# Re-ordering the first thought chain of a fused macaron block: bias products, up product, low weight parts and first gate

### Which function is being tuned?

```python
x_norm = layer_norm(x, in_gamma, in_beta)
thought = x_norm[:, -1, :] @ agg_w + agg_b
for _ in range(K_STEPS):                      # 4
    t = layer_norm(thought, pn_gamma, pn_beta)
    t = gelu(t @ d1_w + d1_b)                 # 256 -> 1024
    thought = thought + (t @ d2_w + d2_b)     # 1024 -> 256
broadcast = (thought @ bc_w + bc_b)[:, None, :]
gate = sigmoid(x @ gate_w + gate_b)
out = x + gate * broadcast
return layer_norm(out, out_gamma, out_beta)
```

### What was edited?

The bias products of the hidden layer (16 one-column products with raw d1_w) are cut in groups and laid between other work of TensorE, the second half now in a PSUM bank of its own. In each of the four steps two of the eight tiles of the up product run ahead of the means. Low weight parts 1 and 2 go from VectorE to GpSimd, and so do the low parts of w_in, in four halves, and the eight output betas, as four pairs. `scale_w_out` moves behind them. ScalarE makes both high parts of w_in and normalises the first pair before its second gelu. The transposes `turn(0, 0..2)` come one step earlier, and gate 0 is laid, product by product, into steps 1 to 3. Small VectorE work is re-ordered.

```diff
 # GpSimd
+            def low(q):
+                pool.wait_ge(w_mid, q + 1)
+                pool.wait_ge(w_left, 2 * (q + 1))
+                pool.tensor_tensor(part(q, 2), w_rest[q], part(q, 1), ALU.subtract).then_inc(w_lo_pool, 1)
+
+            def low_in(t, h):
+                pool.wait_ge(w_in_hi, t + 1)
+                half = slice(h * NI // 2, (h + 1) * NI // 2)
+                pool.tensor_tensor(w_in[:, 1, t, half], raw_in[:, t, half], w_in[:, 0, t, half].bitcast(F32), ALU.subtract).then_inc(w_in_lo, 1)
             inv_root(rs[:, :], vs[:, :], NB).then_inc(rs_done, 1)
+            low(1)
+            low(2)
             thought_rstd(0)
+            ln_rstd(0)
             thought_rstd(1)
-            ln_rstd(0)
+            low_in(0, 0)
             ln_rstd(1)
+            low_in(0, 1)
             thought_rstd(2)
+            low_in(1, 0)
             ln_rstd(2)
+            low_in(1, 1)
             thought_rstd(3)
             ln_rstd(3)
...
+            def pair_beta(g):
+                pair = slice(2 * g, 2 * g + 2)
+                pool.wait_ge(beta_ready, 1)
+                pool.wait_ge(xn_first, 2 * g + 2)
+                pool.tensor_tensor(x_sb[0][:, pair, :], x_sb[0][:, pair, :], bet[:, :].unsqueeze(1).to_broadcast([P, 2, D]), ALU.add)\
+                    .then_inc(xb_first, 1)
...
-            scale_w_out()
+            pair_beta(0)
+            pair_beta(1)
             add_xn(0)
             add_xn(1)
             ln_rstd(OUT1[0])
             ln_rstd(OUT1[1])
+            pair_beta(2)
...
+            pair_beta(3)
             ln_rstd(OUT1[2])
...
+            scale_w_out()
 # ScalarE
             gelu(0)
             in_hi(0)
+            in_hi(1)
+            first_pair(0)
             gelu(1)
-            first_pair(0)
-            in_hi(1)
+            turn(0, 0)
+            halve_affine()
             first_pair(1)
             gelu(2)
-            turn(0, 0)
-            halve_affine()
+            turn(0, 1)
             first_pair(2)
             gelu(3)
-            turn(0, 1)
+            gate(0)
+            turn(0, 2)
 # TensorE
             last_in()
-            bias_of_hidden(0)
+            bias_of_hidden(0, range(0, 2))
+            turn_rows(1)
+            bias_of_hidden(0, range(2, 5))
             thought_agg(0)
-            turn_rows(1)
+            bias_of_hidden(0, range(5, HT))
             first_mean(0)
-            for s in range(STEPS):
-                means(0, s)
-                up(0, s)
-                carried(0, s)
-                if s == 0:
-                    bias_of_hidden(1)
-                if s == 2:
-                    turn(0, 0)
-                if s == 3:
-                    turn(0, 1)
-                down(0, s)
+            bias_of_hidden(1, range(0, 3))
+            up(0, 0, range(0, 2))
+            means(0, 0)
+            up(0, 0, range(2, HT))
+            bias_of_hidden(1, range(3, HT))
+            carried(0, 0)
+            down(0, 0)
+            up(0, 1, range(0, 2))
+            means(0, 1)
+            up(0, 1, range(2, HT))
+            carried(0, 1)
+            turn(0, 0)
+            down(0, 1)
+            gate(0, (0,))
...
+            carried(0, 2)
+            turn(0, 1)
+            down(0, 2)
+            gate(0, (1,))
...
+            carried(0, 3)
+            turn(0, 2)
+            gate(0, (2,))
+            down(0, 3)
...
             spread_bias(0)
-            turn(0, 2)
+            gate(1, (0,))
             spread(0)
-            gate(0)
-            gate(1)
+            gate(1, (1, 2))
             gate(2)
 # VectorE, step 2, and after the chain
             step_shift(2)
+            gate_bias()
             step_sum(2)
...
-            tile_beta(1)
-            tile_beta(2)
-            low_in(0)
-            tile_beta(3)
             gated_1(0)
-            low_in(1)
             gated_1(1)
-            tile_beta(4)
             gated_1(2)
             gated_1(3)
             out_stats(0)
...
-            tile_beta(5)
-            tile_beta(6)
-            tile_beta(7)
```

More of the change, by code:

```diff
@@ L262, in macaron_program @@
         xnT2_ps, xnT2_done, gate2_ps, sg2_done = map(sem, "xnT2_ps xnT2_done gate2_ps sg2_done".split())
-        w_hi, w_left, w_mid, w_lo = map(sem, "w_hi w_left w_mid w_lo".split())
+        w_hi, w_left, w_mid, w_lo, w_lo_pool = map(sem, "w_hi w_left w_mid w_lo w_lo_pool".split())
         centre_done, d2b_done, warm_done = map(sem, "centre_done d2b_done warm_done".split())
@@ L406, in _ @@
             pool.wait_ge(consts_done, 3)
-            pool.wait_ge(vs_done, 1)
+            def low(q):
[6 more added lines that the diff above has]
+                pool.tensor_tensor(w_in[:, 1, t, half], raw_in[:, t, half], w_in[:, 0, t, half].bitcast(F32), ALU.subtract).then_inc(w_in_lo, 1)
             pool.wait_ge(vs_done, 1)
             inv_root(rs[:, :], vs[:, :], NB).then_inc(rs_done, 1)
+            low(1)
+            low(2)
             thought_rstd(0)
+            ln_rstd(0)
             thought_rstd(1)
-            ln_rstd(0)
+            low_in(0, 0)
             ln_rstd(1)
+            low_in(0, 1)
             thought_rstd(2)
+            low_in(1, 0)
             ln_rstd(2)
+            low_in(1, 1)
             thought_rstd(3)
@@ L733, in _ @@
             first_pair(3)
-            turn(0, 2)
-            gate(0)
             gate(1)
+            turn(0, 3)
             gate(2)
@@ L740, in _ @@
             gate(5)
-            turn(0, 3)
             gate(6)
@@ L875, in turn, with gate @@
                 last.then_inc(xnT_ps, 1)
-            def gate(i):
-                if i == 0:
+            def gate(i, parts=(0, 1, 2)):
+                if i == 0 and 0 in parts:
                     pe.wait_ge(ld_gate, all_of(2))
@@ L886, in gate @@
                 dst = bank[(2, 3, 6, 7)[i % 4]][:, 0:D]
[L887 to L892, removed]
+                for t in parts:
+                    if t < KT:
+                        pe.matmul(dst, xnT1[:, t, i * P:(i + 1) * P], w_gate[:, t, :], start=(t == 0), stop=False)
+                if KT in parts:
+                    if i == 0:
+                        pe.wait_ge(ones_r_done, 1)
+                        pe.wait_ge(gate_b_done, 2)
+                    pe.matmul(dst, ones_r[:, :], gate_b_parts[:, :], start=False, stop=True).then_inc(gate_ps, 1)
             def average(at, t, moving):
@@ L939, in first_mean, with bias_of_hidden @@
                 last.then_inc(mean0_ps, 1)
-            def bias_of_hidden(t):
+            def bias_of_hidden(t, tiles):
                 pe.wait_ge(ld_d[t], 16)
                 pe.wait_ge(cols_ready, 1)
-                for m in range(HT):
-                    last = pe.matmul(bank[6][:, t * HT + m:t * HT + m + 1], raw[t][:, m * P:(m + 1) * P], col("pn_beta")[:, t:t + 1],
+                for m in tiles:
+                    last = pe.matmul(bank[6 + t][:, m:m + 1], raw[t][:, m * P:(m + 1) * P], col("pn_beta")[:, t:t + 1],
                                      start=True, stop=True)
-                last.then_inc(c1_ps, 1)
+                if HT - 1 in tiles:
+                    last.then_inc(c1_ps, 1)
             def means(f, s):
@@ L959, in means, with up @@
                 last.then_inc(mean_ps, 1)
-            def up(f, s):
+            def up(f, s, tiles=range(HT)):
                 n = STEPS * f + s
[L964 to L967, removed]
+                if 0 in tiles:
+                    pe.wait_ge(t_lo, n + 1)
+                    if n == 0:
+                        pe.wait_ge(w_lo, 2)
+                        pe.wait_ge(w_lo_pool, 1)
+                        pe.wait_ge(c0_done, 1)
+                        pe.wait_ge(rows_zeroed, 3)
                 width = 4 if n == 0 else 3
-                for m in range(HT):
+                for m in tiles:
                     for c in range(3):
@@ L973, in up @@
                                              start=(c == 0 and t == 0), stop=(c == 2 and t == KT - 1))
-                last.then_inc(h_ps, 1)
+                if HT - 1 in tiles:
+                    last.then_inc(h_ps, 1)
             def carried(f, s):
                 pe.wait_ge(moments_done, STEPS * f + s + 1)
+                if f == 0 and s == 0:
+                    pe.wait_ge(d2b_done, 3)
                 both = bank[5][:, AT_DOWN:AT_DOWN + KT * 3 * NB]
@@ L988, in down @@
                 if n == 0:
-                    pe.wait_ge(w_lo, 8)
+                    pe.wait_ge(w_lo, 4)
+                    pe.wait_ge(w_lo_pool, 2)
                 for m in range(KT):
@@ L1003, in spread @@
             def spread(f):
-                pe.wait_ge(rep_done, NB * (f + 1))
                 for b in range(NB):
+                    pe.wait_ge(rep_done, NB * f + b + 1)
                     for t in range(KT):
@@ L1012, in _ @@
             last_in()
-            bias_of_hidden(0)
+            bias_of_hidden(0, range(0, 2))
+            turn_rows(1)
+            bias_of_hidden(0, range(2, 5))
             thought_agg(0)
```

(80 more changed lines are left out.)

### What does the profiler show before the change?

The page is one execution under the profiler, slowest core; times in us unless marked ns, Lnnn a source line. Parts: engine busy times, 40 slices in busy tenths (PEclk is TensorE's granted clock), DMA queues, the critical chain, the costliest instruction groups (busy, mean ns, idle before and its releaser), DMA issues. The chain is left out here.

```text
span 203.4 us, 4265 instructions
## 1 busy us (share of the span) xinstructions
PE 165.6 (81%) x1537; PEld 135.8 (67%) x1537; DVE 163.0 (80%) x493; ACT 90.9 (45%) x158; POOL 84.3 (41%) x109
## 2 busy tenths in 40 slices
PE   2969357899627998999877799999999999999720
PEld 2959346778516876876663447787697989978610
DVE  1788688796989859999994888876798789847995
ACT  3744244423344358699965643542225203223310
POOL 4103042462563300000099899534742342435580
PEclk9999999999985699999969999999987999999995
DMA  4989400000000000000000000000000000000013
GB/s 150 359 219 331 143 3 3 0 3 0 2 0 0 0 5 0 0 0 0 2 0 5 0 0 0 0 3 0 0 3 2 3 3 5 3 2 26 26 52 103
DMA packets 6769, 7.40 MB, mean 36 GB/s; under 512 B 1591, under 2 KB 6237, under 8 KB 6749
## 3 DMA queue, kind: packets, MB, share of 16 engines
q1 hardware_dynamic: 6452, 6.08, 9.2%
q10 hardware_dynamic: 296, 1.05, 1.5%
HBM read 6.08 MB, written 1.05 MB: 35 GB/s over the span
## 5 line engine op out<-in xcount | busy, mean ns | idle before, releaser
L388 POOL TENSOR_TENSOR rstd<-ve,mhalf 128x2 f32<-128x2 f32 (+1 forms) x24 | 16.8, 700 | 23.6 <-DVE ve L1352 18.0
L1731 DVE SCALAR_TENSOR_TENSOR cv<-seg_ps,conv_w,cv 128x511 f32<-128x511 f32 (+2 forms) x24 | 17.8, 747 | 3.1 <-ACT cv L660 2.6
L388 POOL TENSOR_TENSOR rs<-vs,mhalf 128x2 f32<-128x2 f32 x9 | 7.3, 810 | 27.1 <-DVE vs L1466 23.0
L429 POOL TENSOR_TENSOR seg_mov<-cs_rows,head_of_row 128x1024 fp32r<-128x1024 f32 x2 | 3.8, 1898 | 30.0 <-DVE cs_rows L1755 30.0
L1169 PE MATMUL bank<-w_out,cv 128*128 128x256 f32 x64 | 15.5, 386 | 0.5 <-ACT cv L712 0.5
L1071 PE MATMUL bank<-w_in,xnT 128*128 128x512 f32 x48 | 15.9, 482 | 0.0
L993 PE MATMUL bank<-Hh,w_d 128*128 128x6 bf16 x384 | 11.2, 166 | 5.0 <-DVE Hh L1500 5.0
L993 PEld LDWEIGHTS bank<-Hh,w_d 128*128 128x128 bf16 x384 | 10.6, 100 | 6.4 <-DVE Hh L1500 6.3
L1169 PEld LDWEIGHTS bank<-w_out,cv 128*128 128x128 f32 x64 | 11.5, 190 | 2.2 <-ACT cv L712 1.0
L1058 PE MATMUL seg_ps<-xnT,w_in 128*128 128x512 f32 x48 | 12.7, 404 | 0.1
L1071 PEld LDWEIGHTS bank<-w_in,xnT 128*128 128x128 f32 x48 | 11.1, 240 | 2.6
(11 more groups left out here) (241 smaller groups left out, 482.4 us busy)
## 6 DMA issues: line engine op xcount, KB each, us to landing
E_Sd<-in_L_attn_in_proj_kernel SPq DMA_DIRECT2D x1, 1288.0 KB, 9.8
xc<-in_L_ffn_d_w ACTq DMA_DIRECT2D x2, 512.0 KB, 4.0
xc<-in_L_ffn_d_w SPq DMA_DIRECT2D x2, 512.0 KB, 5.1
x<-in_L_attn_u SPq DMA_DIRECT2D x2, 512.0 KB, 7.0
result<-x SPq DMA_DIRECT2D x8, 128.0 KB, 1.7
w_out<-n_L_attn_out_proj_kernel SPq DMA_DIRECT2D x1, 512.0 KB, 10.7
w_agg<-in_L_ffn_agg_w SPq DMA_DIRECT2D x1, 256.0 KB, 4.9
w_gate<-in_L_ffn_gate_w SPq DMA_DIRECT2D x1, 256.0 KB
```

Of the source, the lines that this page charges most:

```text
L388: return pool.tensor_tensor(dst, src, mhalf[:, 0:1].to_broadcast([P, n]), ALU.pow)
L1731: dve.scalar_tensor_tensor(out=dst, in0=bank[(2, 3, 4)[n % 3]][:, 0:L - k], scalar=conv_w[:, ct, CW - 1 - k:CW - k], in1=dst, op0=ALU.mult ...
```

### What were the times without the change?

| | |
|---|---|
| profiled execution, time | 205.16 us |
| its span | 203.4 us |
| TensorE matmul busy | 165.6 us (81%) |
| VectorE busy | 163.0 us (80%) |
| ScalarE busy | 90.9 us (45%) |
| GpSimd busy | 84.3 us (41%) |
| mean granted TensorE clock, share of full | 0.948 |

### Did it help?

Run time went up by 5.0%.

The kernel became slower: 218.18 us median of 11 runs (214.38 to 219.68) against 207.14 us median of 10 runs of the kernel before (204.89 to 209.53); the ratio is 1.050, with a 95% interval of 1.042 to 1.059. The profiled execution took 220.02 us, 14.9 us more than that of before. Executions of one kernel lie up to 6 us apart, with how far TensorE's granted clock falls late in the run, so whole times are compared lowest with lowest (214.38 with 204.89, +9.5 us) and stages by their landmarks, which lie ahead of those late falls.

What follows compares the result with a forecast made beforehand. TensorE has hardly a gap from the mamba norms on, so the end moves with the mamba stage's start: 1.9 us earlier, plus 0.3 from three betas less later, about 2.2 off 207.2; 205.0 us, 8 in 10 between 202.3 and 207.2.

Steps and rivals of the forecast that it cites:

- VectorE is rid of w_in's low parts and of the betas: Behind the spread, VectorE loses low parts of 1.49 us each, one between the first two gated tiles, and the betas.
- The relief itself: Between first gated tiles and output statistics: less VectorE work, with the first gate ready early, starts the mamba stage 1.9 us earlier.
- The way to the slower side: Thought chain: GpSimd's w_in halves, some 1.6 us each, delay reciprocal roots, holding every step about a microsecond; 209 us.
- Step 0: First step of the thought chain: bias products laid ahead and low parts shared with GpSimd bring the first gelu about 2 us earlier.
- Step 1: given back by ScalarE: Second gelu waits behind two high parts (1.28 us each) and the first pair (1.07), starting near 26.8 where it was 27.26.
- The end of the spread: Where the thought chain's product is spread over the tokens: ends some 0.4 us earlier.
- The first output statistics near 48.9 us: VectorE's first output statistics, behind the gates, start near 48.9 us instead of 50.80, moving the stage 1.9 us.

### Why was the prediction wrong?

The prediction was 205.0 us, between 202.3 and 207.2; the kernel took 218.18.

**The main cause.** While GpSimd runs a large tensor_tensor that reads SBUF (here 256 to 1024 elements per partition), a VectorE instruction with two inputs in SBUF that comes behind it does not finish until it has ended. The change gave GpSimd ten such instructions of 1.2 to 2.8 us. Eight of them lie in the thought chain, the most latency-bound stretch of the kernel, where VectorE runs a closed chain of instructions of 0.2 us, most of them with two SBUF inputs; two lie behind it. With those ten replaced by memsets (which leaves their values out), GpSimd equally busy and every order kept, the first product of in_proj started 9.1 us earlier (64.98 us instead of 74.08). With that work alone added to the kernel before, it started 8.4 us later than before (73.48 instead of 65.04), and the time was 1.046 of the old one. That it is the second SBUF input that waits shows in an instruction with one of its inputs in PSUM: it ran in the middle of a GpSimd tensor_tensor of 1.27 us and took its usual 0.42 us. The holds in the trace add up to about these 9.1 us. From step 1 of the chain on, the second gelu is 1.35 us later than with memsets (28.05 against 26.70), and the holds behind it, each less the 0.16 to 0.18 us that the instruction takes free, are 0.75, 1.25, 0.75, 1.0 and 1.0: 6.1 us to the end of the spread, where the difference is 5.7. Behind it three more follow (the centred output beside a beta, 1.88 us instead of 0.88; the mamba bias beside add_xn, 1.28 instead of 0.15; the next centred output, 1.96 instead of 0.87): 3.2 us. Of these, add_xn was GpSimd's work before the change too, and there the bias went ahead of it.

The medians are 11.0 us apart (218.18 and 207.14), and the first in_proj product starts 9.0 us late. The rest comes behind that product, where the traced execution also has the lower mean clock (0.89 against 0.94); what sets the clock is open.

The Trainium skill states the rule in "SBUF — State Buffer", section "Who interferes with whom": a VectorE instruction with two SBUF inputs contends with a GpSimd instruction that reads SBUF, not with one that only writes it, and whoever is first keeps the other out for its whole length. The traces agree beside the large instructions: held beside a tensor_tensor (1.43 us), free beside memsets (0.18 us), and ended together with the GpSimd instruction to 0.03 us. Beside a small one they don't show it. The reciprocal roots on GpSimd are tensor_tensors too, on 2 elements, and a two-input instruction in the middle of one takes its usual time; the measurement decides. The timeline of the kernel before, both engines:

```profile
25.77 0.69 POOL L388 TENSOR_TENSOR rs<-vs,mhalf 128x2 f32<-128x2 f32 x1 [7.58 <-DVE vs L1466]
...
25.97 0.18 DVE L1473 TENSOR_TENSOR gWm<-gW,moments 128x16 f32<-128x16 f32 x1
```

**"VectorE is rid of w_in's low parts and of the betas": the step that failed.** The prediction took work moved to GpSimd as work gone from VectorE, and priced it by VectorE's rows alone. What it put at nothing, GpSimd's reads holding VectorE, cost 9.1 us at the first in_proj product. The trace of before already had the warning. The second thought chain, late in that kernel, runs beside betas on GpSimd, and there an instruction that takes 0.18 us free takes 0.66 and ends with the beta (170.01 and 169.97):

```profile
169.25 0.72 POOL L403 TENSOR_TENSOR x<-x,bet 128x256 f32<-128x256 f32 x1 [0.86 <-DVE xn L1356]
169.35 0.66 DVE L1500 TENSOR_TENSOR Hh<-Hh 128x16 f32<-128x16 f32 x1
```

It had it from the other side as well: a reciprocal root on GpSimd, 0.69 us elsewhere, took 1.62 beside a VectorE subtraction.

```profile
16.40 1.23 DVE L1367 TENSOR_TENSOR xt<-xc,w_d 128x1024 f32<-128x1024 f32 x1
16.57 1.62 POOL L388 TENSOR_TENSOR rs<-vs,mhalf 128x2 f32<-128x2 f32 x1 [8.87 <-DVE vs L1466]
```

The subtraction ends at 17.63, and the root 0.56 us behind it. These rows were open to the prediction and were not used.

**The relief itself was worth nothing there.** The prediction's gain of 1.9 us at the first output statistics counted on the 1.49 us of w_in's low part leaving VectorE between the first two gated tiles. From the first gated tile to the statistics it takes 3.66 us in the kernel before (47.14 to 50.80). With all of GpSimd's new work back on VectorE and ScalarE's order mended (the second miss, below), the low part still lies in between and it takes 3.67 (44.76 to 48.43); with only ScalarE's order mended, so that GpSimd makes the low parts, 3.75 (50.48 to 54.23). The gates come one per 0.98 us from TensorE and ScalarE, and the low part had only filled VectorE's wait for them. What brought the statistics forward is the first gate, ready before the spread ends: the first gated tile then starts at 44.76 us instead of 47.14.

**The way to the slower side named the wrong victim.** It had GpSimd's halves of w_in's low part run into the reciprocal roots and hold each step by about a microsecond, for 209 us. From step 1 on the roots were on time: in step 1 the root ended at 26.07 us, while the subtraction that VectorE needed beside it was held to 27.61. A hold has about that size, but it falls on VectorE, and from step 1 to step 3 there are one, two and three of them.

**Step 0.** Forecast: first gelu about 2 us earlier, from the bias products laid ahead and the low weight parts shared with GpSimd. It came at 21.37 us (21.58 before); with memsets at 19.42, 2.2 us earlier. Holds of 1.37 and 1.73 us in that step ate the gain. With GpSimd's work back on VectorE it came at 20.33 and 20.67 us, so the bias products and the new orders give about 1 us of the 2.2, and the rest comes from low parts off VectorE, as long as they hold nobody.

**Step 1: given back by ScalarE.** Forecast: second gelu near 26.8 us, behind both high parts and the first pair, since in_proj lands at 23.1. With memsets it started at 26.70, right behind the first pair, and the down product at 27.76 against 27.99 before. Right, and hidden in the changed kernel by the hold.

**The end of the spread, forecast 0.4 us earlier.** It came 5.1 us later in the changed kernel. Without the holds it came 0.6 earlier with memsets (44.89 against 45.46), and 0.2 and 0.7 earlier in the two kernels with the work back on VectorE (45.28 and 44.73). The number fits, but the 0.6 of the memset kernel do not come from the chain: its fourth gelu starts at 38.28 us against 38.20 before, and the spread's products start level and only take less time.

```profile
41.68 3.78 PE L1008 MATMUL bank<-w_bc,th_rep 128*128 128x256 f32 x8
```

```profile
41.70 3.19 PE L1061 MATMUL bank<-w_bc,th_rep 128*128 128x256 f32 x8
```

The first row is of the kernel before, the second of the one with memsets. That the forecast number was met is luck in part.

**"The first output statistics near 48.9 us": a second miss.** The prediction priced the gates on TensorE and did not read ScalarE's order. The change moved ScalarE's evacuation of the fourth transposed pair from behind gate 5 to ahead of gate 2:

```diff
 # ScalarE
             gate(1)
+            turn(0, 3)
             gate(2)
...
             gate(5)
-            turn(0, 3)
             gate(6)
```

TensorE transposes that pair only behind gate 4, so three finished gates waited and VectorE idled 3.49 us. With only that evacuation moved behind gate 4 the statistics started at 54.23 us instead of 56.73, and the first in_proj product 2.5 us earlier. With GpSimd's work back on VectorE as well they started at 48.43, earlier than forecast.

**The sum at the first in_proj product.** The rest of the change, with both causes out, gains 2.4 us (62.67 against 65.04). Taking that gain, the holds 9.1 and the order 2.5, it should start 9.2 us late; it starts 9.0 late. With GpSimd's work back on VectorE the order is worth 3.1 instead of 2.5, so the terms agree to about half a microsecond and not better.

### What carries over to other kernels?

Before work is moved from VectorE to GpSimd, look at what VectorE runs meanwhile: a GpSimd instruction that reads SBUF, here from 256 elements per partition up, costs a chain of small two-input instructions up to its own whole length, however short they are. Ask also whether VectorE waits in that stretch anyway, for then nothing is gained by the move. A trace shows the hold as a tiny instruction with a long busy time that ends with the other engine's; look for it in both directions before trusting an engine's busy share. And when an engine's order is changed, check each instruction's place against the place of its producer in the other engine's order.

### What was not expected of the hardware?

A single-input instruction can be held as well: the tensor_scalar that adds epsilon to a variance took 0.47 us beside a GpSimd tensor_tensor and 0.17 elsewhere, and ended with it. The timeline of the kernel after:

```profile
56.90 1.27 POOL L440 TENSOR_TENSOR sz<-sz,xn 128x512 f32<-128x512 f32 x1 [2.97 <-DVE sz L1581]
...
57.73 0.47 DVE L1409 TENSOR_SCALAR ve<-mv 128x2 f32<-128x2 f32 x1
```

The Trainium skill names tensor_scalar among the operations that can use both port pairs, in "SBUF — State Buffer", section "Who interferes with whom", and this row agrees; the statistics instruction at 56.73, with one input too, took its usual 0.74 us.

TensorE's granted clock was lower over the run in more executions of the changed variants than of the kernel before. In the comparison with memsets, four of seven executions of the kernel before had a mean of 0.948 and took 205.0 to 205.1 us; all four of the kernel with memsets had 0.901 to 0.909. The windows of the kernel before, and then of the kernel with memsets, between 140 and 180 us:

```profile
140.00:180.00 40.00, 39.65 (x582) 34.18 (x581) 32.25 (x119) 10.97 (x24) 16.51 (x23) 0.96 0.01 2
```

```profile
140.00:180.00 40.00, 39.64 (x573) 34.13 (x572) 31.83 (x117) 9.82 (x21) 16.94 (x22) 0.88 0.01 2
```

TensorE is equally busy (39.65 and 39.64 us), its mean clock is 0.96 in one and 0.88 in the other. Between the levels of 2.4 and 1.2 GHz that works out at 3.2 us of the 40 at the lower level against 9.6. Both kernels start in_proj at the same time, 65.04 and 64.98 us, and yet the lowest times are 205.04 and 209.11 in the same comparison. So some 4 us of a gain early in the run can be missing from the whole time, together with a lower clock late in it. What sets the clock off was not tried, four executions are few, and it stays open.
